# Low-rank mixer and LSTM on one core: one strided three-part sum per half and both gate tanhs first

## Chip, core and metric

The kernel runs on one core of a Trainium2 chip. The metric is the device time of the whole program in microseconds, lower is better. Engines are called TensorE (PE), its weight load (PEld), VectorE (DVE), ScalarE (ACT), GpSimd (POOL) and SyncE (SP).

## The reference

Input is x (8 sequences, 1024 time steps, 512 features) and a condition (8 x 512). A first layer derives low-rank factors from the condition and adds a gelu mixer to x; it needs no order in time. The second is an LSTM over the 1024 time steps with a residual, and it starts from the condition:

```python
xz = jnp.einsum('ntd,dk->ntk', x, Wx) + b
c0 = jnp.zeros_like(h0)
def step(carry, xz_t):
    prev_h, prev_c = carry
    z = xz_t + prev_h @ Wh
    ai, af, ao, ag = jnp.split(z, 4, axis=1)
    i, f, o = jax.nn.sigmoid(ai), jax.nn.sigmoid(af), jax.nn.sigmoid(ao)
    next_c = f * prev_c + i * jnp.tanh(ag)
    next_h = o * jnp.tanh(next_c)
    return ((next_h, next_c), next_h)
```

Hidden size is 512, so z has 2048 columns for each of the 8 sequences.

## The kernel before

A set-up phase (some 230 us) loads weights, computes the low-rank factors and scales Wh into two fp16 tensors, `wh_hi` and `wh_lo`, so that fp16 matmuls give nearly fp32 results. The state h is held as fp16 too, in a high and a low part (`h_st`, 16 columns: 8 sequences high, 8 low). Then a loop of 32 blocks (`Fori`) runs 32 written-out time steps each. Beside step t of block n, TensorE also computes a slice of the projection of block n+1 (`project`, L731) and of the mixer of block n+2 (`mix`), and the output of an earlier block is turned and stored.

In a step the 512 hidden features are cut into two halves, 0 and 1, each with its own PSUM bank, semaphores and buffers. For one half the work is: TensorE multiplies h by Wh (`recur`, L749), four column groups at a time; VectorE transposes the bank into lanes (`to_lanes`, L877), which gives for each of 8 chunks of gate columns 8 values of the high part, 8 of the low part and 16 unused; VectorE adds the projected input `xc` to the high part (`add_projection`, L882, into `u`) and the low part to that (`add_low`, L887, into `z`); ScalarE takes tanh of the gates (L845, into `gt`; the sigmoids come from tanh of half the argument) and rescales the output gate (L848, into `os`); VectorE forms the products for the cell (`cell_parts`, L893) and the new cell (`new_cell`, L900); ScalarE takes its tanh (L851, `tc`); VectorE forms h as fp16 and as fp32 (`new_h`, L908 and L909) and the low part of h (`h_rest`, L916). TensorE starts the next step's matmuls with the first two chunks of h when half 0 is ready (24 matmuls), and takes the last two chunks when half 1 is ready. GpSimd copies h into a history (`keep_h`, L642).

The order of each engine's work is the order of the program text. VectorE's: transpose 0, u0, z0, transpose 1, parts0, u1, cell0, z1, h0 (two instructions), parts1, rest0, cell1, h1 (two), rest1. ScalarE's: the copy of the projected input of this step into `xc` (`xz_step`, L809), mixer and projection evacuations of the step, then for half 0 gate tanh, output gate, cell tanh, then the same for half 1. Every dependence is a semaphore; one is waited on by VectorE before the first transpose for `xc`, and it is incremented by L809.

Of the kernel before, what the change touches and what calls it, by code (L numbers as in the profile page):

```python
# [23 lines left out]
def lowrank_mixer_then_lstm(nc, x, cond, base_up, base_down, ln_gamma, ln_beta, W1, bias1,  # L24
# [35 lines left out]
    with ExitStack() as ctx:  # L60
        def sb(name, shape, dt):
            return ctx.enter_context(nc.sbuf_tensor(name, shape, dt))
# [458 lines left out]
        y_t = take(P, P)  # L521
        y_n = [take(P, D) for _ in range(TT)]
        h_st = sb("h_st", [P, 2, KC, 2 * NB], F16)
        zt = [sb(f"zt{i}", [P, 8, 32], F32) for i in range(2)]
        u = [sb(f"u{i}", [P, 8, NB], F32) for i in range(2)]
        z = [sb(f"z{i}", [P, 8, NB], F32) for i in range(2)]
        gt = [sb(f"gt{i}", [P, 10, NB], F32) for i in range(2)]
        os_ = [sb(f"os{i}", [P, 2, NB], F32) for i in range(2)]
        parts = [sb(f"parts{i}", [P, 4, NB], F32) for i in range(2)]
        cell2 = [g[:, 8:10, :] for g in gt]  # L530
        xc = sb("xc", [P, NCB, NB], F32)
        hc = sb("hc", [P, 2, KC, NB], F32)
        tc = [sb(f"tc{i}", [P, 2, NB], F32) for i in range(2)]

# [3 lines left out]
        state_ok = sem("state_ok")  # L538
        z_ps = pair("z_ps")
        zt_ok = pair("zt_ok")  # L540
        u_ok = pair("u_ok")
        z_ok = pair("z_ok")
        gt_ok = pair("gt_ok")
        parts_ok = pair("parts_ok")
# [50 lines left out]
        with nc.Block() as block:  # L595
# [188 lines left out]
            def _(act):  # L784
# [21 lines left out]
                                             bias=bias_z[:, cb:cb + 1], scale=proj_s).then_inc(proj_ok, 1)  # L806

                def xz_step(pos):
                    nc.scalar.activation(xc[:], xz[:, :, :, bass.ds(pos, 1)].rearrange("p a b t -> p a (b t)"),  # L809
                                         ACT.Copy).then_inc(xc_ok, 1)  # L810

                def take_y(n, k):
                    tt, B = k // KC, k % KC
                    act.wait_ge(y_ps, n * (TT * KC) + (k + 2))
                    if B == 0:
                        act.wait_ge(y_free[tt], n + 1)
                    nc.scalar.activation(y_n[tt].rearrange("a (q B p) -> a B q p", q=KC, B=KC)[:, B],
                                         y_bank[:, 0:P].rearrange("a (q p) -> a q p", q=KC), ACT.Copy,
                                         scale=1.0 / H_SCALE).then_inc(y_ok, 1)

                act.sem_inc(y_ok, 1)
                for s in range(MIX_END):
# [6 lines left out]
                with act.Fori(0, NBLK) as n:  # L829
                    for s in range(TB):  # L830
                        t = n * TB + s

                        if s > 0:
                            xz_step((n & 1) * TB + s)
                        else:
                            act.wait_ge(h0_in, 1)
                            xz_step((n & 1) * TB)
                        mix(n + 2, s)
                        if s % KC == KC - 1:
                            take_projection(n + 1, s // KC)  # L840
                        if s % KC == 1:
                            take_y(n, s // KC)
                        for half in range(2):
                            act.wait_ge(z_ok[half], t + 1)
                            nc.scalar.activation(gt[half][:, 0:8, :], z[half][:], ACT.Tanh, scale=gate_s).then_inc(gt_ok[half], 1)  # L845

                            act.wait_ge(gt_ok[half], t + 1)
                            nc.scalar.activation(os_[half][:], gt[half][:, 4:6, :], ACT.Copy, bias=0.5 * H_SCALE,  # L848
                                                 scale=0.5 * H_SCALE)
                            act.wait_ge(cell_ok[half], t + 1)  # L850
                            nc.scalar.activation(tc[half][:], cell2[half], ACT.Tanh, scale=0.5).then_inc(tc_ok[half], 1)  # L851
                for k in range(TT * KC):
                    take_y(NBLK, k)

# [1 line left out]
            def _(dve):  # L856
# [17 lines left out]

                def to_lanes(half, t):
                    dve.wait_ge(z_ps[half], t + 1)  # L876
                    nc.vector.transpose(zt[half][:].rearrange("p a b -> p (a b)"),  # L877
                                        z_bank[half][:, 0:256]).then_inc(zt_ok[half], 1)

                def add_projection(half, t):  # L880
                    dve.wait_ge(zt_ok[half], t + 1)
                    nc.vector.tensor_tensor(u[half][:], zt[half][:, :, 0:NB],  # L882
                                            xc[:, 8 * half:8 * half + 8, :], ALU.add).then_inc(u_ok[half], 1)

                def add_low(half, t):
                    dve.wait_ge(u_ok[half], t + 1)
                    nc.vector.tensor_tensor(z[half][:], zt[half][:, :, NB:2 * NB], u[half][:],  # L887
                                            ALU.add).then_inc(z_ok[half], 1)

                def cell_parts(half, t):  # L890
# [47 lines left out]
                with dve.Fori(0, NBLK) as n:  # L938

                    for s in range(TB):  # L940
                        t = n * TB + s
                        par = s & 1
                        mix(n + 2, s)
                        dve.wait_ge(xc_ok, t + 1)
                        dve.wait_ge(hs_ok, t + 1)
                        to_lanes(0, t)
                        add_projection(0, t)
                        add_low(0, t)
                        to_lanes(1, t)
                        cell_parts(0, t)  # L950
                        add_projection(1, t)
                        new_cell(0, t)
                        add_low(1, t)
                        new_h(0, par, t)
                        cell_parts(1, t)
                        h_rest(0, par, t)
                        new_cell(1, t)
                        new_h(1, par, t)
# [28 lines left out]
```

## Time and profile before

| | before |
|---|---|
| median of 3 runs | 4651.82 us (4648.46 to 4654.45) |
| span of the profiled execution | 4657.2 us |
| PE busy | 4121.3 us, 88% |
| DVE busy | 3071.5 us, 66%, 16731 instructions |
| ACT busy | 2017.2 us, 43%, 8239 instructions |
| POOL busy | 411.5 us, 9% |
| mean granted TensorE clock | 0.979 of full speed |

Busy time is the sum of the instructions' durations on an engine, overlaps counted once. Matmuls are pipelined and their ends are modelled, so a busy PE is not a PE at its peak. A line of the profile that ends in "[0.82 <-PE bank L749]" says that the engine sat idle 0.82 us before the instruction, until the instruction of L749 on PE that wrote `bank` released it. Line numbers are those of the kernel before.

### The profile page before, as it was taken

The page shows a single profiled execution, that of the slowest core. Times are in us where ns is not written, and L with a number is a line of the kernel's source. Part 1 is how long each engine was busy: PE and PEld are TensorE (multiplying, and loading weights), DVE is VectorE, ACT ScalarE, POOL GpSimd, SP SyncE. Part 2 cuts the span into 40 slices and gives each one's busy share as a digit, 9 for nine tenths or more (in the row PEclk, how much of TensorE's full clock was granted, in tenths as well). Part 3 has the DMA queues.
Part 4 walks back from the last instruction along what each step waited for, and adds up shares of the span by engine and source line. Part 5 has one row for each costly group of instructions (what it writes and reads, how often), then busy time and mean ns, then how long its engine had stood idle before and what let it go on. Part 6 is the DMA issues. An engine that isn't in the chain of part 4 may idle for free.

```text
span 4657.2 us, 189581 instructions
## 1 busy us (share of the span) xinstructions
PE 4121.3 (88%) x74209; PEld 2855.2 (61%) x74209; DVE 3071.5 (66%) x16731; ACT 2017.2 (43%) x8239; POOL 411.5 (9%) x1373
## 2 busy tenths in 40 slices
PE   4898888898888889888889888889988888988888
PEld 2566666666666666666666666666666666666665
DVE  3276666676666667666667666667666666766666
ACT  0144444444444444444444444444444444444444
POOL 0000000000000000000000000000000000000001
PEclk8999999999999999999999999999999999999999
DMA  9200000000000000000000000000000000000000
GB/s 303 105 10 12 12 5 12 12 12 10 12 12 6 12 12 9 12 12 5 12 12 11 11 12 8 10 12 12 10 12 12 5 12 12 9 12 12 5 12 16
DMA packets 41507, 95.17 MB, mean 20 GB/s; under 512 B 12024, under 2 KB 12024, under 8 KB 39456
## 3 DMA queue, kind: packets, MB, share of 16 engines
q1 hardware_dynamic: 37200, 77.16, 5.6%
q8 instruction: 643, 10.53, 1.0%
q0 software_dynamic: 608, 4.26, 0.4%
q14 instruction: 384, 3.15, 0.2%
q10 hardware_dynamic: 2672, 0.08, 0.0%
HBM read 64.09 MB, written 17.30 MB: 17 GB/s over the span
## 4 chain that ended last, share of the span: by engine, by line
DVE 50%; PE 31%; issue 8%; ACT 7%; DVEq 1%; POOL 0%; POOLq 0%
PE bank L749 26%; DVE zt L877 17%; DVE u L882 7%; ACT tc L851 7%; DVE parts L893 6%; DVE h_st L908 5%; DVE z L887 5%; DVE h_st L916 4%; DVE gt L900 3%; PE bank L731 3%; DVE hc L909 3%; DVEq L876 1%; PE bank L704 1%; PE bank L674 1%; PE bank L682 0%
## 5 line engine op out<-in xcount | busy, mean ns | idle before, releaser
L749 PE MATMUL bank<-wh_hi,h_st 128*16 128x256 f16 x32768 | 1951.4, 276 | 346.7 <-DVE h_st L916 255.8
L749 PE MATMUL bank<-wh_lo,h_st 128*16 128x256 f16 x32768 | 1942.2, 275 | 0.0
L877 DVE STREAM_TRANSPOSE zt<-bank 128x256 f32<-128x256 f32 x2048 | 914.4, 446 | 896.6 <-PE bank L749 896.3
L749 PEld LDWEIGHTS bank<-wh_hi,h_st 128*16 128x16 f16 x32768 | 816.9, 90 | 1073.2 <-DVE h_st L916 992.0
L731 PE MATMUL bank<-arena,wx_l 128*128 (+1 forms) x4224 | 1213.7, 410 | 106.0 <-issue 103.8
L845 ACT ACTIVATE gt<-z 128x64 f32<-128x64 f32 x2048 | 524.7, 256 | 1796.3 <-DVE z L887 1796.3
L731 PEld LDWEIGHTS bank<-arena,wx_l 128*128 128x128 f32 x4224 | 727.6, 191 | 394.4 <-issue 331.4
L749 PEld LDWEIGHTS bank<-wh_lo,h_st 128*16 128x16 f16 x32768 | 816.3, 90 | 64.4
L851 ACT ACTIVATE tc<-gt 128x16 f32<-128x16 f32 x2048 | 441.3, 215 | 462.2 <-DVE gt L900 462.2
L908 DVE TENSOR_TENSOR h_st<-os,tc 128x16 f16<-128x16 f32 x2048 | 360.1, 176 | 398.7 <-ACT tc L851 288.3
L642 POOL COPY arena<-hc 128x32 f32 x1024 | 246.0, 240 | 4011.7 <-DVE hc L909 4011.7
L887 DVE TENSOR_TENSOR z<-zt,u 128x64 f32<-128x64 f32 x2048 | 460.3, 225 | 35.2
L882 DVE TENSOR_TENSOR u<-zt,xc 128x64 f32<-128x64 f32 x2048 | 453.7, 222 | 35.2
L848 ACT ACTIVATE os<-gt 128x16 f32<-128x16 f32 x2048 | 441.3, 216 | 64.5
L809 ACT ACTIVATE xc<-arena 128x128 f32 x1024 | 423.1, 413 | 82.8 <-issue 82.2
L893 DVE SCALAR_TENSOR_TENSOR parts<-gt 128x32 f32<-128x32 f32 x2048 | 392.6, 192 | 0.0
L916 DVE TENSOR_TENSOR h_st<-hc,h_st 128x16 f16<-128x16 f32 x2048 | 352.0, 172 | 35.0
L900 DVE SCALAR_TENSOR_TENSOR gt<-parts 128x16 f32<-128x16 f32 x2048 | 351.9, 172 | 0.0
L909 DVE TENSOR_TENSOR hc<-os,tc 128x16 f32<-128x16 f32 x2048 | 347.0, 169 | 0.0
L692 PE MATMUL bank<-arena,based 128*128 128x256 f32 x1088 | 300.2, 379 | 0.0
L714 PE MATMUL bank<-arena,baseu 128*128 128x256 f32 x1088 | 300.2, 379 | 0.0
L804 ACT ACTIVATE arena<-bank,bias_z 128x256 f32 (+1 forms) x528 | 217.2, 460 | 23.6 <-PE bank L731 23.6
(109 smaller groups left out, 1601.1 us busy)
## 6 DMA issues: line engine op xcount, KB each, us to landing
arena<-in_L_cond_W_dram SPq DMA_DIRECT2D x16, 2048.0 KB, 18.2
arena<-in_x_dram SPq DMA_DIRECT2D x288, 64.0 KB, 1.9
out_dram<-arena SPq DMA_DIRECT2D x264, 64.0 KB, 1.6
arena<-in_L_cond_Wh_dram SPq DMA_DIRECT2D x4, 1024.0 KB, 20.3
arena<-in_L_cond_Wx_dram POOLq DMA_DIRECT2D x4, 1024.0 KB, 20.8
arena<-in_L_cond_W_dram SPq DMA_DIRECT2D x1, 1024.0 KB, 5.8
arena<-in_L_cond_base_up_dram SPq DMA_DIRECT2D x1, 1024.0 KB, 9.0
based<-in_L_cond_base_down_dram SPq DMA_DIRECT2D x4, 256.0 KB, 17.6
```

Source lines behind the costliest of these rows:

```text
L731: mm = nc.tensor.matmul(proj_bank[i][:, 0:TOK], wx_l[:, kb, 2 * turn + i, :], x2s[:, bass.ds((m & (XS - 1)) * KC + kb, 1), :].rearrange("p ...
L749: mm = nc.tensor.matmul(z_bank[n_half][32 * q:32 * q + 2 * NB, 0:256], h_st[:, parity, kb, :], wh_v[part][:, kb, :, q, 64 * n_half:64 * n_ ...
L845: nc.scalar.activation(gt[half][:, 0:8, :], z[half][:], ACT.Tanh, scale=gate_s).then_inc(gt_ok[half], 1)
L851: nc.scalar.activation(tc[half][:], cell2[half], ACT.Tanh, scale=0.5).then_inc(tc_ok[half], 1)
L877: nc.vector.transpose(zt[half][:].rearrange("p a b -> p (a b)"), z_bank[half][:, 0:256]).then_inc(zt_ok[half], 1)
L882: nc.vector.tensor_tensor(u[half][:], zt[half][:, :, 0:NB], xc[:, 8 * half:8 * half + 8, :], ALU.add).then_inc(u_ok[half], 1)
L887: nc.vector.tensor_tensor(z[half][:], zt[half][:, :, NB:2 * NB], u[half][:], ALU.add).then_inc(z_ok[half], 1)
L893: nc.vector.scalar_tensor_tensor(out=parts[half][:], in0=gt[half][:, 0:4, :], scalar=1.0, in1=gt[half][:, 6:10, :], op0=ALU.add, op1=ALU.m ...
L900: nc.vector.scalar_tensor_tensor(out=cell2[half], in0=parts[half][:, 2:4, :], scalar=0.5, in1=parts[half][:, 0:2, :], op0=ALU.mult, op1=AL ...
L908: nc.vector.tensor_tensor(h_st[:, 1 - par, ch, 0:NB], os_[half][:], tc[half][:], ALU.mult)
L909: nc.vector.tensor_tensor(hc[:, par, ch, :], os_[half][:], tc[half][:], ALU.mult).then_inc(h32_ok[half], 1)
L916: nc.vector.tensor_tensor(h_st[:, 1 - par, ch, NB:2 * NB], hc[:, par, ch, :], h_st[:, 1 - par, ch, 0:NB], ALU.subtract).then_inc(h_ok[half ...
```

## The change

One buffer `zs` takes the place of `xc` and the two `zt`: for each half and each of the 8 chunks it has 8 values of projected input, then the 32 that the transpose writes (8 high, 8 low, 16 unused). ScalarE writes the projected input there, in runs of 8. In place of the two additions one `tensor_reduce` with add sums the three parts, read with a step of 8 elements as the innermost axis. The wait for the projected input moves from before the first transpose to before the first sum. VectorE takes `cell_parts` of half 1 ahead of `new_h` of half 0. ScalarE takes gate tanh and output gate of both halves first, then both cell tanhs.

```diff
-        zt = [sb(f"zt{i}", [P, 8, 32], F32) for i in range(2)]
-        u = [sb(f"u{i}", [P, 8, NB], F32) for i in range(2)]
+        zs = sb("zs", [P, 2, 8, NB + 32], F32)
-        xc = sb("xc", [P, NCB, NB], F32)
...
-                    nc.scalar.activation(xc[:], xz[:, :, :, bass.ds(pos, 1)].rearrange("p a b t -> p a (b t)"),
+                    nc.scalar.activation(zs[:].rearrange("p h c k -> p (h c) k")[:, :, 0:NB],
+                                         xz[:, :, :, bass.ds(pos, 1)].rearrange("p a b t -> p a (b t)"),
                                          ACT.Copy).then_inc(xc_ok, 1)
...
+                def gates(half, t):
+
+                    act.wait_ge(z_ok[half], t + 1)
+                    nc.scalar.activation(gt[half][:, 0:8, :], z[half][:], ACT.Tanh, scale=gate_s).then_inc(gt_ok[half], 1)
+                    act.wait_ge(gt_ok[half], t + 1)
+                    nc.scalar.activation(os_[half][:], gt[half][:, 4:6, :], ACT.Copy, bias=0.5 * H_SCALE,
+                                         scale=0.5 * H_SCALE)
+
+                def cell_tanh(half, t):
+
+                    act.wait_ge(cell_ok[half], t + 1)
+                    nc.scalar.activation(tc[half][:], cell2[half], ACT.Tanh, scale=0.5).then_inc(tc_ok[half], 1)
...
-                        for half in range(2):
...
+                        gates(0, t)
+                        gates(1, t)
+                        cell_tanh(0, t)
+                        cell_tanh(1, t)
...
-                    nc.vector.transpose(zt[half][:].rearrange("p a b -> p (a b)"),
-                                        z_bank[half][:, 0:256]).then_inc(zt_ok[half], 1)
-
-                def add_projection(half, t):
+                    nc.vector.transpose(zs[:, half, :, NB:NB + 32],
+                                        z_bank[half][:, 0:256].rearrange("p (a b) -> p a b", b=32)).then_inc(zt_ok[half], 1)
+
+                def sum_parts(half, t):
+
                     dve.wait_ge(zt_ok[half], t + 1)
-                    nc.vector.tensor_tensor(u[half][:], zt[half][:, :, 0:NB],
-                                            xc[:, 8 * half:8 * half + 8, :], ALU.add).then_inc(u_ok[half], 1)
-
-                def add_low(half, t):
-                    dve.wait_ge(u_ok[half], t + 1)
-                    nc.vector.tensor_tensor(z[half][:], zt[half][:, :, NB:2 * NB], u[half][:],
+                    nc.vector.tensor_reduce(z[half][:],
+                                            zs[:, half, :, 0:3 * NB].rearrange("p c (k b) -> p c b k", k=3), AX_X,
                                             ALU.add).then_inc(z_ok[half], 1)
...
-                        dve.wait_ge(xc_ok, t + 1)
                         dve.wait_ge(hs_ok, t + 1)
                         to_lanes(0, t)
-                        add_projection(0, t)
-                        add_low(0, t)
+                        dve.wait_ge(xc_ok, t + 1)
+                        sum_parts(0, t)
                         to_lanes(1, t)
                         cell_parts(0, t)
-                        add_projection(1, t)
+                        sum_parts(1, t)
                         new_cell(0, t)
-                        add_low(1, t)
+                        cell_parts(1, t)
                         new_h(0, par, t)
-                        cell_parts(1, t)
                         h_rest(0, par, t)
                         new_cell(1, t)
                         new_h(1, par, t)
```

## Rows read from the trace of the kernel before

**Rows 1.** Page, the chain of work that ended last, by line

```profile
PE bank L749 26%; DVE zt L877 17%; DVE u L882 7%; ACT tc L851 7%; DVE parts L893 6%; DVE h_st L908 5%; DVE z L887 5%; DVE h_st L916 4%; DVE gt L900 3%; PE bank L731 3%; DVE hc L909 3%; DVEq L876 1%; PE bank L704 1%; PE bank L674 1%; PE bank L682 0%
```

**Rows 2.** Transposes L877: count, duration ns min/median/max, first and last start

```profile
L877 DVE STREAM_TRANSPOSE zt<-bank x2048: 441/449/451, 230.9 to 4642.0; 128x256 f32<-128x256 f32 x187
```

**Rows 3.** Timeline of VectorE, one step: start us, duration us, instruction, idle before

```profile
2002.69 0.45 DVE L877 STREAM_TRANSPOSE zt<-bank 128x256 f32<-128x256 f32 x1 [0.82 <-PE bank L749]
2003.18 0.22 DVE L882 TENSOR_TENSOR u<-zt,xc 128x64 f32<-128x64 f32 x1
2003.43 0.22 DVE L887 TENSOR_TENSOR z<-zt,u 128x64 f32<-128x64 f32 x1
2003.58 0.44 DVE L877 STREAM_TRANSPOSE zt<-bank 128x256 f32<-128x256 f32 x1
2003.98 0.19 DVE L893 SCALAR_TENSOR_TENSOR parts<-gt 128x32 f32<-128x32 f32 x1
2004.09 0.22 DVE L882 TENSOR_TENSOR u<-zt,xc 128x64 f32<-128x64 f32 x1
...
2004.34 0.23 DVE L887 TENSOR_TENSOR z<-zt,u 128x64 f32<-128x64 f32 x1
...
2004.89 0.19 DVE L893 SCALAR_TENSOR_TENSOR parts<-gt 128x32 f32<-128x32 f32 x1
2005.00 0.17 DVE L916 TENSOR_TENSOR h_st<-hc,h_st 128x16 f16<-128x16 f32 x1
2005.11 0.18 DVE L900 SCALAR_TENSOR_TENSOR gt<-parts 128x16 f32<-128x16 f32 x1
2005.57 0.17 DVE L908 TENSOR_TENSOR h_st<-os,tc 128x16 f16<-128x16 f32 x1 [0.28 <-ACT tc L851]
...
2005.87 0.17 DVE L916 TENSOR_TENSOR h_st<-hc,h_st 128x16 f16<-128x16 f32 x1
2006.86 0.45 DVE L877 STREAM_TRANSPOSE zt<-bank 128x256 f32<-128x256 f32 x1 [0.82 <-PE bank L749]
```

**Rows 4.** Waits: who waited for what, us in total, times, longest us

```profile
PEld bank L749 <- DVE h_st L916: 992.0, 1920, 1.4
...
PE bank L731 <- issue: 103.8, 31, 3.7
```

**Rows 5.** Timeline of ScalarE in the same step

```profile
2003.69 0.26 ACT L845 ACTIVATE gt<-z 128x64 f32<-128x64 f32 x1 [2.00 <-DVE z L887]
...
2004.42 0.21 ACT L851 ACTIVATE tc<-gt 128x16 f32<-128x16 f32 x1 [0.23 <-DVE gt L900]
2004.60 0.26 ACT L845 ACTIVATE gt<-z 128x64 f32<-128x64 f32 x1
2004.89 0.21 ACT L848 ACTIVATE os<-gt 128x16 f32<-128x16 f32 x1
2005.32 0.22 ACT L851 ACTIVATE tc<-gt 128x16 f32<-128x16 f32 x1 [0.22 <-DVE gt L900]
2005.44 0.42 ACT L809 ACTIVATE xc<-arena 128x128 f32 x1
```

**Rows 6.** Timeline of TensorE's weight loads, where the last chunks of h start

```profile
2006.10 0.10 PEld L749 LDWEIGHTS bank<-wh_hi,h_st 128*16 128x16 f16 x4 [0.33 <-DVE h_st L916]
```

**Rows 7.** Groups by line and form: count, busy us, mean or median ns

```profile
L329 DVE TENSOR_REDUCE arena<-arena 128x1 f32<-128x2048 f32 x4 | 8.9, 2280 | 11.9 <-DMA arena<-in_L_cond_Wh_dram 11.9
...
L391 DVE COPY arena<-bank 64x512 f32<-64x512 f32 x1 | 0.7, 671 | 0.0
...
L936 DVE TENSOR_TENSOR arena<-arena,h_z 128x128 f32<-128x128 f32 x1 | 0.4, 414 | 0.9 <-ACT arena L804 0.9
...
L322 DVE TENSOR_TENSOR b_c<-arena 128x64 f32<-128x64 f32 x4 | 1.1, 274 | 0.1
```

**Rows 8.** Windows: stretch, busy us per engine, granted clock; a turn, a step

```profile
2290.80:2294.30 3.50, 0.00 (x0) 0.00 (x0) 2.33 (x15) 1.33 (x6) 0.24 (x1) 0.75 0.03 7
2303.80:2308.00 4.20, 3.19 (x80) 2.12 (x72) 2.86 (x16) 1.67 (x7) 0.24 (x1) 1.00 0.02 4
```

More of the change, by code:

```diff
@@ L540, in lowrank_mixer_then_lstm @@
         zt_ok = pair("zt_ok")
-        u_ok = pair("u_ok")
         z_ok = pair("z_ok")
@@ L842, in _ @@
                             take_y(n, s // KC)
-                        for half in range(2):
[L844 to L851, printed above, removed]
+                        gates(0, t)
+                        gates(1, t)
+                        cell_tanh(0, t)
+                        cell_tanh(1, t)
                 for k in range(TT * KC):
```

## Prediction

> **What bounds the kernel now.** I read the chain that ended last first. TensorE is busy most of the span on the page, yet the chain is half VectorE, and line by line it names the recurrence: the matmuls of L749, the transpose, both additions, the cell, h [rows 1]. TensorE's mix and projection lines hold only a few per cent of it, so that work lies beside the recurrence. Then I read how regular the recurrence is. The transposes of L877 run from 230.9 to 4642.0 us, two to a step [rows 2]. One step, from the transpose of half 0 to the next one, takes 2006.86 - 2002.69 = 4.17 us [rows 3]. There are 1023 such intervals. In 31 of them TensorE stands at a turn of the loop for 103.8 us in all, waiting for its own instructions [rows 4]. The other 992 take 992 x 4.17 = 4137 us, which leaves about 8.8 us for each turn. So the time is 992 equal steps, and the question is what one step becomes.
>
> Inside the step I write offsets from its first transpose (2002.69 is 0), T for a transpose, 0 and 1 for the halves [rows 3, 5, 6]: T0 0, u0 0.49, z0 0.74, T1 0.89, gate tanh gt0 1.00, parts0 1.29, u1 1.40, z1 1.65, cell tanh tc0 1.73, gt1 1.91, parts1 and os1 2.20, rest0 (L916) 2.31, cell1 2.42, tc1 2.63, h1 2.88, rest1 3.18, TensorE starts on the last h chunks 3.41, next T0 4.17. Two things are to be seen there. T1 starts 0.15 after z0 with no idle time noted before it, so it follows VectorE and not TensorE. And cell1 starts 0.11 after rest0, with parts1 done by then: the two halves are interleaved so that each fills the other's gaps.
>
> **The sum of three parts.** Two dependent additions of 64 elements (0.22 each, start to start 0.25) become one reduction that reads 3 x 64 = 192 elements and writes 64. No row of before shows a short strided reduction, so its duration d has to be bounded. A VectorE instruction of this kind costs about 0.155 us plus a price per element: from 0.17 at 16 elements to 0.22 at 64 is 1.04 ns each [rows 3], and the long reduction takes 2280 ns for 2048 contiguous elements, 1.04 ns each above 0.15 [rows 7]. If the reduction reads one element per such step, d = 0.155 + 192 x 1.04 ns = 0.354. But its three parts lie 32 bytes apart and the innermost axis runs over them, so no two reads in sequence are neighbours. Rows with such steps are dearer: L936 adds 128 elements at 256-byte steps in 414 ns, (414 - 155) / 128 = 2.02 ns each; L322 writes 64 elements at 32-byte steps in 274 ns, (274 - 155) / 64 = 1.86 ns each [rows 7]. ScalarE shows it for reads alone: its copy L809 gathers 128 elements at 256-byte steps in 0.42 us, while its 16 and 64 contiguous ones take 0.21 and 0.26 [rows 5], some 1.8 ns against 1.0 each. At 2.02 ns the reduction takes d = 0.155 + 0.388 = 0.54. I take 0.54, because the row for the same engine with far-apart accesses is the nearest, and keep 0.34 and 0.58 as ends. Below 0.34 it would have to read more than an element per 1.04 ns, which no fp32 row of a two-input or reducing instruction does.
>
> The Trainium skill speaks on both sides here. "VectorE: DVE Perf Modes", section Mode 1x (REGULAR), says that the baseline mode gives one result a cycle even for fp32 with odd strides; by that alone the reduction would cost what the contiguous ones cost, the case B below. "Advanced Engine Details and Errata", section SBUF Cachelines, says that full rate needs at least two hits on a 16-byte line and that a new line at each access is penalised; this trace's L936 agrees with the second (2.02 ns an element against 1.04), and it would give case A.
>
> **Smaller edits on the path.** The transpose now writes runs of 32 elements into rows of 40. L391 copies 512 elements rearranged in runs of 32 in 671 ns [rows 7], which is 0.14 us and 1.04 ns each, the contiguous price, so I take nothing; if it cost a tenth of a transpose it would be 0.04 twice. ScalarE's copy of the projected input now writes runs of 8: it ends 0.42 after 2005.44, that is 2005.86, and is first needed by the sum after the transpose of 2006.86 [rows 3, 5], so 1.4 us cover it and even a doubled copy is hidden. The wait for it moves from before T0 to before the first sum; T1 and all behind it on VectorE queue behind that wait, but it has long been satisfied, and nothing is gained either, since T0 waits for TensorE [rows 3]. No DMA and no SyncE or GpSimd instruction moves.
>
> **The new order, which is what costs.** On ScalarE tc0 now stands behind gt1 and os1. On VectorE parts1 moves ahead of h0, while cell1 stays behind h0, its fp32 copy and rest0. Step by step, with the start-to-start times of before:
> - sum0 at 0.49; gt0 at 0.49 + d + 0.035; T1 at 0.49 + d - 0.08 (the next instruction starts some 0.08 before one ends: 2003.43 + 0.22 against 2003.58). In A that is 0.95, later than today's 0.89, so half 1's matmuls are done; in B it is 0.76, and if they were not, it could wait until 0.89 at most, 0.13.
> - parts0 = gt0 + 0.29. sum1 is 0.11 behind parts0: 0.925 + d, just later than T1 + 0.49 = 0.90 + d.
> - gt1 = sum1 + d + 0.035 = 0.96 + 2d; os1 0.29 later (2004.60 to 2004.89); tc0 0.12 behind os1, as the copy stands behind tc1 (2005.32 to 2005.44) [rows 5]. So tc0 = gt1 + 0.41 = 1.37 + 2d, against 1.73 now. cell0 is done well before.
> - h0 0.25 later, rest0 0.30 later (as tc1, h1, rest1: 2005.32, 2005.57, 2005.87) [rows 3, 5], cell1 0.11 later, tc1 0.21, h1 0.25, rest1 0.30, next T0 0.99 (2005.87 to 2006.86).
> The step is 1.37 + 0.25 + 0.30 + 0.11 + 0.21 + 0.25 + 0.30 + 0.99 + 2d = **3.78 + 2d**. It equals today's 4.17 at d = 0.195, less than one of the additions that are removed (0.22). With d = 0.54 the step is 4.86, +0.69. TensorE does not come in between: rest1 follows rest0 by 0.87 as now (2005.00 to 2005.87), and at that spacing it already waits 0.33 for the last chunks [rows 6].
>
> At the 31 turns TensorE stands 3.35 us on average and then has its own backlog before the next recurrence, so 0.69 more on the other engines is hidden; if not, it is 31 x 0.69 = 21 us more. The last step has its tail, so 993 x 0.69 = 685 us. Against the profiled execution's span of 4657.2 that is 5342; the median of the three runs, 4651.8, is 5.4 lower, so I predict **5337 us**.
>
> **Rivals.**
> - **A, the forecast**: reads at 2.02 ns an element; d from 0.50 to 0.58 gives steps of 4.78 to 4.94 and 5258 to 5417 us, up to 5438 with the turns. Chance 0.61.
> - **B, the stride is free**: d = 0.354, step 4.49, 993 x 0.32 = 316, so 4968 us; 4940 with d = 0.34. For it: runs of reductions at 1.04 ns, and that L322 and L936 also write far apart, so their price may be the write's. Against it: ScalarE's read-only row. Chance 0.32.
> - **C, TensorE's granted clock falls**: it stands idle longer in each step. Now it is 1.00 in a step, but it read 0.75 on average over an idle 3.50 us of a turn [rows 8], and 0.5 of full speed is 1.2 GHz. If that happened in every step the 0.76 from the last chunks to T0 could double: up to 993 x 0.76 = 755 on top of A, about 6090 us. Against it: the idle stretches of a step stay below about 2.1 us (the longest wait for h now, 1.4 [rows 4], plus 0.7), far less than that turn's. Chance 0.04.
> - **D, the other side, not slower**: what sets the step is half 1 alone, and tc0 coming late costs nothing. Then only gt1 counts: with d = 0.354 it comes at 1.67 instead of 1.91, 0.24 earlier, 993 x 0.24 = 238 us less, 4414 us. cell1 follows gt1 by 0.51 if only half 1 counts (2004.60 to 2005.11) and tc0 by 0.25 + 0.30 + 0.11 = 0.66 through h0 and rest0; so D decides where tc0 starts at least 0.15 before gt1, as it does today by 0.18. In the new order tc0 starts 0.41 after gt1, since ScalarE takes its instructions in the order of the program, so VectorE would hold cell1 back in any case. It would need an engine that lets cell1 pass h0. Chance 0.02.
> - **E, it does not do what it says**: the reduction reads more than one element per 1.04 ns and costs no more than about 0.2, so that the late tc0 just eats what the sums gave: within 10 us of 4652. Chance 0.01.
>
> **How the numbers follow.** A and B are one mechanism with two prices; together 0.93. A range that holds 8 in 10 must reach from B to A: 4940 to 5430. About 0.2%, 9 us, is what a measurement of this kernel can tell from no change. Slower by more: A, B and C, 0.97. Faster: D, 0.02. Within: E, 0.01.
>
> **What the profile after would show.** One TENSOR_REDUCE line of 128x64 from 128x192, x2048: mean near 540 ns is A, near 350 is B. ScalarE's timeline: gt0, os0, gt1, os1, tc0, tc1, with tc0 0.12 after os1. Among the waits, VectorE's h0 (L908) should wait for tc in both halves, 2048 times instead of 1024. T0 to T0 should be 3.78 + 2d whatever d is; if it is not, the order was read wrong. The granted clock in a step should stay 1.00. The forecast is wrong if d is off, or if cell1 does not start right behind rest0.

## The result and the profile after

The changed kernel takes **4990.3 us** (median of 4, 4989.7 to 4991.5) against 4651.2 before: ratio 1.0729, 95% interval 1.0714 to 1.0744. It is slower by 339 us. I had forecast 5337 with a range of 4940 to 5430; the measured time is rival B's (4968), not the forecast's.

The page of the changed kernel: span, busy time, the chain by line, and the groups that changed. They answer to [rows 1] and [rows 2].

```profile
span 4988.7 us, 188557 instructions
PE 4125.9 (83%) x74209; PEld 2851.2 (57%) x74209; DVE 3062.3 (61%) x14683; ACT 1946.6 (39%) x8239; POOL 413.3 (8%) x1373
...
PE bank L746 31%; DVE zs L883 16%; DVE z L889 13%; ACT gt L822 5%; ACT os L824 4%; DVE h_st L919 4%; DVE h_st L911 3%; DVE parts L896 3%; ACT tc L830 2%; DVE hc L912 2%; PE bank L728 2%; PE bank L671 1%; DVEq L888 0%; DVEq L882 0%; PE bank L711 0%
...
L889 DVE TENSOR_REDUCE z<-zs 128x64 f32<-128x192 f32 x2048 | 759.6, 371 | 105.6
```

VectorE is no busier than before, with 2048 instructions fewer: two additions of 0.22 became one sum of 0.371. ScalarE's gate tanh (L822) and output gate (L824) are now on the chain; neither is among the lines of [rows 1]. There is also a new wait: h now waits for the cell tanh 2048 times, in both halves, where it was 1024.

```profile
DVE h_st L911 <- ACT tc L830: 452.5, 2048, 0.3
```

One step of the changed kernel, VectorE's timeline, to be laid beside [rows 3]:

```profile
1148.51 0.45 DVE L883 STREAM_TRANSPOSE zs<-bank 128x256 f32<-128x256 f32 x1 [0.79 <-PE bank L746]
1149.07 0.38 DVE L889 TENSOR_REDUCE z<-zs 128x64 f32<-128x192 f32 x1
1149.36 0.44 DVE L883 STREAM_TRANSPOSE zs<-bank 128x256 f32<-128x256 f32 x1
...
1149.87 0.37 DVE L889 TENSOR_REDUCE z<-zs 128x64 f32<-128x192 f32 x1
...
1150.56 0.19 DVE L896 SCALAR_TENSOR_TENSOR parts<-gt 128x32 f32<-128x32 f32 x1 [0.24 <-ACT gt L822]
1150.91 0.18 DVE L911 TENSOR_TENSOR h_st<-os,tc 128x16 f16<-128x16 f32 x1 [0.16 <-ACT tc L830]
...
1151.21 0.18 DVE L919 TENSOR_TENSOR h_st<-hc,h_st 128x16 f16<-128x16 f32 x1
1151.30 0.17 DVE L903 SCALAR_TENSOR_TENSOR gt<-parts 128x16 f32<-128x16 f32 x1
...
1152.05 0.18 DVE L919 TENSOR_TENSOR h_st<-hc,h_st 128x16 f16<-128x16 f32 x1
1153.02 0.45 DVE L883 STREAM_TRANSPOSE zs<-bank 128x256 f32<-128x256 f32 x1 [0.79 <-PE bank L746]
```

And ScalarE's, beside [rows 5]:

```profile
1150.28 0.26 ACT L822 ACTIVATE gt<-z 128x64 f32<-128x64 f32 x1 [0.30 <-DVE z L889]
1150.56 0.22 ACT L824 ACTIVATE os<-gt 128x16 f32<-128x16 f32 x1
1150.68 0.20 ACT L830 ACTIVATE tc<-gt 128x16 f32<-128x16 f32 x1
```

Gate tanh 1 comes at 1.77 of the step (1150.28 - 1148.51), 0.14 earlier than before. But cell tanh 0 comes at 2.17, 0.44 later, 0.12 behind the output gate of half 1; low part 0 of h at 2.70, 0.39 later; and cell 1, whose parts have been ready since 2.24 or so, starts at 2.79, 0.09 behind that low part. The step is 4.51 us here, 4.50 in the mean, against 4.17.

One more thing is new in the step, and the timelines above do not list it, as a wait is not counted as work: an instruction of its own on VectorE, ahead of the first sum. The chain in order of time shows it between the transpose of 1148.51 and the sum of 1149.07 ("issue" is time for which the profile shows no wait):

```profile
1149.00 0.02 DVEq L888
1149.02 0.04 issue
```

The first sum now waits for two semaphores, the transpose's and the moved one for the projected input, and such an instruction stands only where there is more than one (L888 has 1024, one for the two sums of a step). It starts at 0.49 of the step, where the addition used to start, and the sum follows 0.07 later, at 0.56. In return the wait ahead of the first transpose, for two semaphores instead of three, is shorter: from its start to the transpose's it is 0.06 us (1148.45 to 1148.51) where it was 0.09 (2002.60 to 2002.69). In the mean of the regular steps it is 0.064 more there and 0.028 less here, so the moved wait costs about 0.036 us a step net, 36 us over 993 steps; that is an estimate, as no run has the sum with the wait left where it was.

**Where the 331.5 us between the two spans lie** (4988.7 - 4657.2), from the starts of the first transposes of all steps. Of the 1023 intervals, 960 went from 4.175 to 4.500 in the mean, which is 312 us. The eighth step of each of the 32 blocks takes 4.86, another 32 x 0.68 = 22. The 31 turns of the loop fell from 8.68 to 8.59, -3. Start and tail: +0.6.

### The profile page after: what moved, and what is told of

Read it like the earlier page. It is cut to its first block, busy times and chain, and to the rows that moved or that the text cites. A ratio compares the mean times of both kernels' runs of the same rounds, so it can differ in the third digit from the quotient of the medians.

```text
span 4988.7 us, 188557 instructions
## 1 busy us (share of the span) xinstructions
PE 4125.9 (83%) x74209; PEld 2851.2 (57%) x74209; DVE 3062.3 (61%) x14683; ACT 1946.6 (39%) x8239; POOL 413.3 (8%) x1373
## 4 chain that ended last, share of the span: by engine, by line
DVE 42%; PE 34%; ACT 12%; issue 8%; DVEq 1%; POOL 0%; POOLq 0%
PE bank L746 31%; DVE zs L883 16%; DVE z L889 13%; ACT gt L822 5%; ACT os L824 4%; DVE h_st L919 4%; DVE h_st L911 3%; DVE parts L896 3%; ACT tc L830 2%; DVE hc L912 2%; PE bank L728 2%; PE bank L671 1%; DVEq L888 0%; DVEq L882 0%; PE bank L711 0%
## 5 line engine op out<-in xcount | busy, mean ns | idle before, releaser
L883 DVE STREAM_TRANSPOSE zs<-bank 128x256 f32<-128x256 f32 x2048 | 909.4, 444 | 855.2 <-PE bank L746 854.8
L822 ACT ACTIVATE gt<-z 128x64 f32<-128x64 f32 x2048 | 524.6, 256 | 2033.3 <-DVE z L889 2033.3
L889 DVE TENSOR_REDUCE z<-zs 128x64 f32<-128x192 f32 x2048 | 759.6, 371 | 105.6
L830 ACT ACTIVATE tc<-gt 128x16 f32<-128x16 f32 x2048 | 424.1, 207 | 635.9 <-DVE gt L903 635.9
L824 ACT ACTIVATE os<-gt 128x16 f32<-128x16 f32 x2048 | 441.7, 216 | 64.4
L806 ACT ACTIVATE zs<-arena 128x128 f32 x1024 | 424.2, 414 | 81.4 <-issue 80.8
L903 DVE SCALAR_TENSOR_TENSOR gt<-parts 128x16 f32<-128x16 f32 x2048 | 339.9, 166 | 0.0
L711 PEld LDWEIGHTS bank<-arena,baseu 128*128 128x128 f32 x1088 | 206.6, 190 | 28.4 <-issue 0.4
```

The lines of the kernel that those rows point to most:

```text
L711: nc.tensor.matmul(mix_out(10 + B)[:, 0:TOK], baseu[:, term, B * P:(B + 1) * P], midT[:, term, :], start=(term == 0), stop=False)
L883: nc.vector.transpose(zs[:, half, :, NB:NB + 32], z_bank[half][:, 0:256].rearrange("p (a b) -> p a b", b=32)).then_inc(zt_ok[half], 1)
L889: nc.vector.tensor_reduce(z[half][:], zs[:, half, :, 0:3 * NB].rearrange("p c (k b) -> p c b k", k=3), AX_X, ALU.add).then_inc(z_ok[half], 1)
```

## Experiments

Offsets are again from the first transpose of a step. Ratios are to the kernel before, timed on the same chip.

### The two parts apart

The order alone, with both additions kept:

```diff
-                        add_low(1, t)
-                        new_h(0, par, t)
-                        cell_parts(1, t)
+                        add_low(1, t)
+                        cell_parts(1, t)
+                        new_h(0, par, t)
...
+                        gates(0, t)
+                        gates(1, t)
+                        cell_tanh(0, t)
+                        cell_tanh(1, t)
```

> The kernel before with its two additions kept, and only the new order of VectorE (cell parts of half 1 ahead of h of half 0) and of ScalarE (both gate tanhs and output gates, then both cell tanhs). Theory 1 (the order is what costs, the sum gives some of it back): gate tanh 1 stays at 1.91 us of the step, cell tanh 0 goes 0.41 behind it to 2.32, and everything after follows; the step is 4.72 us instead of 4.17, so about 4651 + 993 x 0.55 = 5197 us, slower than the changed kernel. Rival (the reduction is what costs, the order is harmless or helps): at or below 4651 us.

Measured: 5149 us, ratio 1.1065 (1.1047 to 1.1084); step 4.68. Its ScalarE:

```profile
2047.62 0.26 ACT L824 ACTIVATE gt<-z 128x64 f32<-128x64 f32 x1 [0.40 <-DVE z L895]
...
2048.03 0.20 ACT L832 ACTIVATE tc<-gt 128x16 f32<-128x16 f32 x1
```

The step began at 2045.70, so gate tanh 1 is at 1.92, where it was before, and cell tanh 0 at 2.33. The order costs more alone than the whole change does, though 48 us less than the 5197 expected: h of half 0 and cell 1 each follow 0.02 sooner than taken. Its first addition starts at 0.48 of the step and its wait ahead of the transpose takes 0.09, as before, so the new order is not what moved these in the changed kernel.

The sum, with its layout and the moved wait, in the old order of both engines:

```diff
-                        gates(1, t)
-                        cell_tanh(0, t)
+                        cell_tanh(0, t)
+                        gates(1, t)
...
-                        cell_parts(1, t)
                         new_h(0, par, t)
+                        cell_parts(1, t)
```

> The changed kernel with both engines' old order, so that only the three-part sum (and its layout) is new. Theory 1: transpose 0.85, sum of half 1 at 1.36, gate tanh 1 is held behind cell tanh 0 (cell 0 stands behind the sum of half 1), so it comes at 1.97 instead of 1.91; the step is 4.22 to 4.28 us, 4700 to 4760 us. Rival (the reduction alone makes the 339 us): about 4990 us. Second rival (the sum alone is a gain, since it saves VectorE an instruction): below 4640 us.

Measured: 4707 us, ratio 1.0112 (1.0095 to 1.0129); step 4.20, at the low end of what was expected. Its ScalarE, in a step that began at 2043.80:

```profile
2045.64 0.21 ACT L830 ACTIVATE tc<-gt 128x16 f32<-128x16 f32 x1 [0.38 <-DVE gt L903]
2045.76 0.24 ACT L822 ACTIVATE gt<-z 128x64 f32<-128x64 f32 x1
```

Cell tanh 0 is at 1.84, late by 0.11, because cell 0 stands behind the longer sum of half 1; gate tanh 1 stands behind it and comes at 1.96, though its input has been ready for some 0.2 us. So the sum is no gain in the old order. Of the 61 us between the profiled spans only 31 lie in the regular steps, about what the moved wait is estimated at; 13 lie in the eighth steps, 14 in the turns of the loop and 4 ahead of the first step.

The four together, step in us:

| | old order | new order |
|---|---|---|
| two additions | 4.17 | 4.68 |
| one sum, wait moved | 4.20 | 4.50 |

The order costs 0.51 with the additions and 0.30 with the sum; the sum with the moved wait costs 0.03 in the old order and gives 0.18 back in the new one, where gate tanh 1, which stands behind both sums, is on the chain. The wait's 0.036 is in both figures: without it the sum would by that estimate cost nothing in the old order and give 0.21 in the new one.

### Which engine's order

ScalarE's old order alone, VectorE's as changed:

```diff
                         gates(0, t)
-                        gates(1, t)
                         cell_tanh(0, t)
+                        gates(1, t)
                         cell_tanh(1, t)
```

> The changed kernel with ScalarE's old order alone; VectorE keeps the changed one. Theory 1 (both engines' orders hold half 1 behind half 0): cell tanh 0 comes at 1.84 of the step instead of 2.17, but gate tanh 1 now waits behind it, 1.97 instead of 1.76, and on VectorE h 0 waits behind cell parts 1 (2.26): low part 0 at 2.66, cell 1 at 2.76 against 2.79; step 4.45 to 4.48 us, about 4950 us. Rival (ScalarE's order alone is the fault): the step falls to that of the sum alone, 4.20, about 4707 us.

Measured: 4922 us, ratio 1.0566 (1.0548 to 1.0583); step 4.44. VectorE of a step that began at 2041.24:

```profile
2043.47 0.19 DVE L896 SCALAR_TENSOR_TENSOR parts<-gt 128x32 f32<-128x32 f32 x1 [0.43 <-ACT gt L822]
2043.58 0.17 DVE L911 TENSOR_TENSOR h_st<-os,tc 128x16 f16<-128x16 f32 x1
```

Cell tanh 0 is back at 1.84, and VectorE could form h of half 0 at about 2.09; it waits in parts of half 1 until 2.23 and h follows at 2.34. VectorE's new order alone is enough to hold half 0 behind half 1: undoing ScalarE's gains only 0.06 of the 0.30 us. ScalarE's new order with VectorE's old one was not run, so what it costs by itself is not shown.

One move on VectorE, cell 1 ahead of h of half 0:

```diff
                         cell_parts(1, t)
+                        new_cell(1, t)
                         new_h(0, par, t)
                         h_rest(0, par, t)
-                        new_cell(1, t)
```

> The changed kernel with one move: VectorE computes cell 1 before h of half 0; ScalarE's order stays. Theory 1: cell 1 at 2.27 instead of 2.79, so half 1's h is ready at about 3.13 instead of 3.53; but the low part of half 0 stays at 2.70, and TensorE's first 24 matmuls become the limit (low part 0 + 1.61, as the run with another interleaving showed: 2.46 and 4.07): step 4.30 us, about 4800 us. Rival (the step hangs on half 1 alone): step 4.08 to 4.10, about 4590 us.

Measured: 4806 us, ratio 1.0316 (1.0290 to 1.0340); step 4.32. Half 1's low part of h now starts at 3.08 instead of 3.54 (2044.85 and 2041.77 in its timeline), 0.46 earlier, yet the step fell only by 0.18. TensorE shows why: its weight loads wait for h only once in the step, for half 0's.

```profile
2044.70 0.10 PEld L746 LDWEIGHTS bank<-wh_hi,h_st 128*16 128x16 f16 x4 [1.30 <-DVE h_st L919]
```

Its 24 matmuls on half 0's chunks run until half 1's are long ready, so half 0 sets the step: its low part at 2.70 + 1.62 = 4.32. The rival, a step that hangs on half 1 alone, is out, and rival D with it.

### An order that gains

Cell tanh 0 between gate tanh 1 and its output gate, and cell 1 between h and the low part of half 0:

```diff
-                        gates(1, t)
-                        cell_tanh(0, t)
+                        gate_tanh(1, t)
+                        cell_tanh(0, t)
+                        out_gate(1, t)
                         cell_tanh(1, t)
...
                         cell_parts(1, t)
                         new_h(0, par, t)
-                        h_rest(0, par, t)
                         new_cell(1, t)
+                        h_rest(0, par, t)
```

> The changed kernel with another order. ScalarE: gate tanh 0, output gate 0, gate tanh 1, cell tanh 0, output gate 1, cell tanh 1. VectorE: as changed, but cell 1 between h of half 0 and its low part. Theory 1 (the cost is that cell tanh 0 stands behind output gate 1 and cell 1 behind the low part of h): cell tanh 0 at 1.90, low part 0 at 2.45, cell 1 at 2.34, low part 1 at 3.10; TensorE's 24 first matmuls then become the limit (2.45 + 0.22 + 0.67 + 0.75 = 4.09); step 4.07 to 4.12 us, 4550 to 4600 us, faster than both kernels. Rival (the reduction itself costs the time): hardly below 4990 us.

Measured: **4558 us, ratio 0.9794 (0.9778 to 0.9811)**; step 4.07. Its timelines, from the step that began at 2045.61:

```profile
2047.37 0.26 ACT L829 ACTIVATE gt<-z 128x64 f32<-128x64 f32 x1 [0.29 <-DVE z L900]
2047.54 0.20 ACT L839 ACTIVATE tc<-gt 128x16 f32<-128x16 f32 x1
2047.66 0.22 ACT L833 ACTIVATE os<-gt 128x16 f32<-128x16 f32 x1
```

```profile
2047.77 0.17 DVE L922 TENSOR_TENSOR h_st<-os,tc 128x16 f16<-128x16 f32 x1
...
2047.95 0.17 DVE L914 SCALAR_TENSOR_TENSOR gt<-parts 128x16 f32<-128x16 f32 x1
2048.07 0.17 DVE L930 TENSOR_TENSOR h_st<-hc,h_st 128x16 f16<-128x16 f32 x1
```

Cell tanh 0 fits into the 0.29 between gate tanh 1 and output gate 1, so nothing of half 1 waits for it. VectorE runs without a gap from the parts of half 1 (2047.66) to the low part of half 0, which starts at 2.46. The same reduction that came with a loss of 7% is part of a gain of 2%.

The same interleaving with the two additions, and the wait for the projected input where it was:

> The two additions of before with the interleaving that was fastest with the sum (cell tanh 0 between gate tanh 1 and output gate 1; cell 1 before the low part of half 0). Theory 1: gate tanh 1 at 1.91, cell tanh 0 at 2.08, low part 0 at 2.62, TensorE the limit: step 4.23 to 4.27, 4715 to 4750 us, so slower than before, and the sum is worth 0.16 to 0.2 us a step in this order. Rival (the interleaving is the whole gain, the sum does nothing): about 4560 us.

Measured: 4727 us, ratio 1.0146 (1.0129 to 1.0163); step 4.25. In this order the sum, with the moved wait in it, is worth 0.18 us a step, and as built it takes both to gain: each alone is slower than the kernel before.

TensorE takes only half 0's matmuls when half 0's h is ready:

```diff
                         recur(par, 0, (0, 1), start=True)
-                        recur(par, 1, (0,), start=True)
                         pe.wait_ge(h_ok[1], t + 1)
                         recur(par, 0, (2, 3), stop=True).then_inc(z_ps[0], 1)
+                        recur(par, 1, (0,), start=True)
                         recur(par, 1, (1,))
```

> The fastest interleaving so far, and TensorE takes only half 0's 16 matmuls with the first two chunks of h; half 1's 8 follow after half 0's last. If TensorE's 24 first matmuls are the limit there (0.05 us a step): the step becomes low part 1 (3.08) + 0.97 = 4.05 us instead of 4.07, less up to 0.02 for a later transpose of half 1: 4535 to 4558 us. If the limit is VectorE and ScalarE alone: the same 4558 us or a little more.

Measured: 4549 us, ratio 0.9770 (0.9749 to 0.9792); step 4.04, as the first case had it. TensorE's wait for half 1's h is back, which the kernel with 24 matmuls has no longer:

```profile
2045.25 0.10 PEld L746 LDWEIGHTS bank<-wh_hi,h_st 128*16 128x16 f16 x4 [0.30 <-DVE h_st L930]
```

The step is shorter, but the two ratios' intervals overlap and the runs were not side by side, so that this version beats the one above in whole time is not shown. Both beat both kernels.

### What a far-apart read costs

The disputed term was the price of an element in the sum. First in place: the sum reads its 192 elements in the order in which they lie.

```diff
-                                            zs[:, half, :, 0:3 * NB].rearrange("p c (k b) -> p c b k", k=3), AX_X,
+                                            zs[:, half, :, 0:3 * NB].rearrange("p c (b k) -> p c b k", k=3), AX_X,
```

> The changed kernel, but the sum reads its 192 elements in the order in which they lie (it sums three neighbours, so the gates are fed other numbers and the output is not the reference's); the count of elements and the order of all work stay. If distance costs 19 ns in a reduction (354 against 373): gate tanh 0 0.02 and gate tanh 1 0.04 earlier, step 4.46, 4950 to 4960 us. If the distance cost as the forecast had it, the reduction would fall by 190 ns.

Measured: 4941 us, ratio 1.0606 (1.0589 to 1.0624); step 4.455. The reduction's median duration is 350 ns:

```profile
L889 DVE TENSOR_REDUCE z<-zs x2048: 343/350/355, 233.2 to 4922.6; 128x64 f32<-128x192 f32 x187
```

So the order of reads costs some 22 ns, not 190. But then why does L936 take 414 [rows 7]? Three kernels measured single instructions behind the last step of the kernel before.

> The kernel before, with nine more VectorE instructions behind its last step, four times each, on buffers that are free by then; they add nothing to the output. Six additions of 128 elements: contiguous; one input read at 32-byte steps; one input read at 256-byte steps; output written at 32-byte steps; output written at 256-byte steps; read and written at 256-byte steps. Three reductions from 192 to 64: parts side by side; parts 32 bytes apart as in the change; parts 256 bytes apart. If the far-apart price of L936 (414 ns) is the write's: contiguous and both reads near 290 ns, writes near 400. If it is the read's beyond some distance: 256-byte reads near 400, 32-byte reads near 290. By the reading on which the forecast stood (every far-apart access costs 2 ns) both reads would be near 400. Reductions: 355 for the first, 371 for the second in either case; the third tells whether distance matters.

Durations min/median/max of four each: additions of 128 contiguous (L974), one input at 32 bytes (L976) and at 256 (L978), output at 32 (L980) and at 256 (L982), both at 256 (L984); reductions contiguous (L986) and as in the change (L988).

```profile
L974 DVE TENSOR_TENSOR arena<-arena x4: 291/318/345, 4636.3 to 4647.9; 128x128 f32<-128x128 f32 x4
L976 DVE TENSOR_TENSOR arena<-arena x4: 382/426/542, 4636.7 to 4648.2; 128x128 f32<-128x128 f32 x4
L978 DVE TENSOR_TENSOR arena<-arena x4: 370/370/372, 4637.3 to 4648.6; 128x128 f32<-128x128 f32 x4
L980 DVE TENSOR_TENSOR arena<-arena x4: 387/390/481, 4637.7 to 4649.0; 128x128 f32<-128x128 f32 x4
L982 DVE TENSOR_TENSOR arena<-arena x4: 372/374/413, 4638.1 to 4649.5; 128x128 f32<-128x128 f32 x4
L984 DVE TENSOR_TENSOR arena<-arena x4: 416/417/629, 4638.5 to 4649.9; 128x128 f32<-128x128 f32 x4
L986 DVE TENSOR_REDUCE arena<-arena x4: 353/354/354, 4639.0 to 4650.3; 128x64 f32<-128x192 f32 x4
L988 DVE TENSOR_REDUCE arena<-arena x4: 373/374/379, 4639.4 to 4650.7; 128x64 f32<-128x192 f32 x4
```

Far-apart reads do cost an addition some 80 to 95 ns over 128 elements, and far-apart writes as much; a read and a write together cost 125. That answers for L936, which reads an input and writes at 256-byte steps: its 414 is this 416. The reduction of the change pays 20. Its third form, parts 256 bytes apart, has a mean of 372: the distance is not it. GpSimd and ScalarE still work in this stretch, which may be what widens some of the ranges; I compare the lowest values.

> The kernel before with twelve other VectorE instructions behind its last step, four times each; they add nothing to the output. Additions of 64 and of 256 elements, contiguous and with one input at 32-byte steps; one of 128 with both inputs at 32-byte steps; copies of 128 contiguous and at 32-byte steps, a multiplication by a constant at 32-byte steps; reductions of 384 elements contiguous and with parts 32 bytes apart, to 128; reductions of 384 to 8, contiguous and every element 32 bytes from the last. If a far-apart input costs an addition per element: 0.04 more at 64, 0.18 more at 256; if it is a fixed price: 0.09 both. If a reduction reads far-apart elements at full rate: 0.02 more at most for all three; if the 0.02 at 192 is a price per element, 0.04 at 384.

From this kernel: reductions of 384 elements to 128, contiguous (L990) and with parts 32 bytes apart (L992), and of 384 to 8, each element 32 bytes from the last (L994); contiguous, that one takes 553 (L996).

```profile
L990 DVE TENSOR_REDUCE arena<-arena x4: 552/554/554, 4651.3 to 4668.6; 128x128 f32<-128x384 f32 x4
L992 DVE TENSOR_REDUCE arena<-arena x4: 593/593/594, 4651.9 to 4669.2; 128x128 f32<-128x384 f32 x4
L994 DVE TENSOR_REDUCE arena<-arena x4: 839/839/843, 4652.5 to 4669.9; 128x8 f32<-128x384 f32 x4
```

A reduction does pay, 286 ns over 384 elements, when each element lies alone; it pays 40 when three parts are read in turn. The price is per element: additions with one far-apart input took 42 ns more at 64 elements (266 against 224) and 186 more at 256 (610 against 424). Two far-apart inputs cost an addition of 128 no more than one (386 against 382). A copy of 128 rose only from 226 to 274, 0.38 ns an element. The third kernel tells the two kinds of access apart: three parts 4096 bytes apart, the neighbour within a part 4, 8, 16 or 32 bytes on.

> The kernel before with eight VectorE instructions behind its last step, four times each, which add nothing to the output. Four reductions from 192 to 64 whose three parts are 4096 bytes apart, so that no two reads in sequence are near each other; the neighbour within a part is 4, 8, 16 or 32 bytes on. Two additions of 128 with one input at 8- and at 16-byte steps. Two reductions from 384 to 8 at 8- and 16-byte steps. Theory (it is not the jump between two reads in sequence that costs, but that each element needs a short block of memory of its own; three parts whose neighbours are read within the next few reads are free): reductions near 0.37 at 4 bytes, and rising with the step within a part to about 0.50 at 16 or 32; additions 0.29 at 8 bytes and 0.37 to 0.38 at 16; long reductions 0.55 at 8 and up to 0.84 at 16. Rival (a reduction of short groups hides its reads whatever they are): all four reductions near 0.37.

In this order, then the addition at 8 and 16 bytes, and the long reduction at 8 and 16 bytes:

```profile
L974 DVE TENSOR_REDUCE arena<-arena x4: 372/373/373, 4647.3 to 4659.7; 128x64 f32<-128x192 f32 x4
L976 DVE TENSOR_REDUCE arena<-arena x4: 430/432/432, 4647.7 to 4660.1; 128x64 f32<-128x192 f32 x4
L978 DVE TENSOR_REDUCE arena<-arena x4: 499/499/506, 4648.1 to 4660.5; 128x64 f32<-128x192 f32 x4
L980 DVE TENSOR_REDUCE arena<-arena x4: 491/492/496, 4648.7 to 4661.1; 128x64 f32<-128x192 f32 x4
L982 DVE TENSOR_TENSOR arena<-arena x4: 291/293/293, 4649.2 to 4661.6; 128x128 f32<-128x128 f32 x4
L984 DVE TENSOR_TENSOR arena<-arena x4: 377/378/383, 4649.5 to 4661.9; 128x128 f32<-128x128 f32 x4
L986 DVE TENSOR_REDUCE arena<-arena x4: 552/553/553, 4650.0 to 4662.3; 128x8 f32<-128x384 f32 x4
L988 DVE TENSOR_REDUCE arena<-arena x4: 824/826/830, 4650.6 to 4662.9; 128x8 f32<-128x384 f32 x4
```

The values come where the theory had them, and the rival is out. Jumping between three places is nearly free as long as each place is read on at the next address (373, wherever the parts lie). With one element for every 16 bytes within a part the same reduction takes 499, which is 0.75 ns an element above the 354 of a fully contiguous one; at 32 bytes no more. A single stream at 8 bytes is free and at 16 is not. So what costs most is that a stretch of 16 bytes gives only one element, not that two reads in sequence lie apart. One value asks for more: at 8 bytes within a part every 16 bytes still give two elements, and the reduction of three parts pays 59 ns (432 against 373) where the single stream pays nothing. Why is open. The change's sum takes eight neighbours from each part.

### The long eighth step

Every kernel with the sum so far, and none with the additions, has one step in each block that is 0.36 longer, the eighth (the two fastest have also a seventeenth that is 0.12 to 0.15 longer). In the changed kernel TensorE's last matmuls for it come at their usual distance (1157.11, 0.34 behind the first of their sixteen), and VectorE's wait for them, L882, ends in time; then the transpose comes 0.40 behind it instead of 0.04:

```profile
1157.45 0.02 DVEq L882
1157.47 0.40 issue
1157.87 0.46 DVE zs L883
```

The other thing that this transpose waits for, GpSimd's copy of h, had ended by 1156.99. So VectorE stands there between two of its own instructions. Eight small memsets ahead of VectorE's loop:

> The changed kernel with eight small memsets on VectorE ahead of the loop, which move every later instruction of VectorE by eight places. In the kernels with the sum one step of each block, the eighth, takes 0.36 us more, and no engine has more work there. If that is VectorE waiting for its own instructions at a fixed place of the program: the long step moves, vanishes or changes size (by up to 32 x 0.36 = 12 us in all). If it hangs on what the other engines do in the eighth step: it stays where it is, 4990 us.

Measured: 4992 us, ratio 1.0723 (1.0696 to 1.0750): nothing in sum. But the eighth step is 4.50 again, and the first one behind the turn is 4.94 in the mean where it was 4.54, up to 5.6. There the sum comes late behind VectorE's own wait, by the same 0.4 in most blocks:

```profile
1124.91 0.02 DVEq L889
1124.93 0.41 issue
1125.34 0.37 DVE z L890
```

So the long step is tied to a place in VectorE's program and not to the work of the eighth step, and it costs 32 x 0.36 = 12 us in all. That VectorE waits there for its own instructions to be brought in is the likely reading; no row names it. Nor does the place move by eight instructions: counted over all that the trace records of VectorE, the late instruction stands 138 behind the block's first transpose in the changed kernel and 2 behind it here, which with the eight ahead is 128 places earlier in the program. The Trainium skill ("Advanced Engine Details and Errata", section ISA Cache) gives an instruction cache of two lines with 256 instructions each; places 128 apart are no confirmation of that size.

## Why the prediction missed

- **What bounds the kernel, 992 equal steps**: right. 960 of the 1023 intervals moved together, and all experiments are read from one step.
- **The new order, step = 3.78 + 2d**: right in form and nearly in size. With the measured d = 0.371 it gives 4.52, and 4.50 was measured. Cell tanh 0 starts 0.12 behind output gate 1 and cell 1 behind low part 0, as written. That it comes out 0.02 apart is in part luck, as small misses offset each other: the sum starts 0.56 behind its transpose where I took the addition's 0.49, since the moved wait puts an instruction between them, while h of half 0 follows its cell tanh in 0.23, cell 1 its low part in 0.09 and the next transpose the last low part in 0.97, each 0.02 less than taken.
- **The price of the sum, d = 0.54**: this is the step that failed. I took 2.02 ns an element from L936, because no two reads of the sum in sequence are neighbours. Measured were 371 ns, that is (371 - 155) / 192 = 1.13 ns. L936 reads one element out of every 256 bytes, and writes so too; the sum reads all eight of a run, only in turn with two other runs, and writes contiguously. The runs with single instructions showed that this, and not the jump, sets the price. The term was worth 2 x 0.17 x 993 = 336 us of the forecast, and 5337 - 336 = 5001 is within 11 us of what came; the rest is the long eighth steps (+12) and the small terms above (some -24).
- **Rival B, d = 0.354**: this is what happened, 4968 forecast and 4990 measured, the sum 17 ns dearer than in it and the eighth steps 12 us on top, the small terms above against them. I had 0.32 on it and 0.61 on A. Its argument, that the price of L322 and L936 may be the write's, is wrong all the same: reads cost an addition as much as writes.
- **The smaller edits at nothing**: two hold, one does not. The transpose into rows of 40 is 444 ns in the mean against 446 (its median is 449 in both, [rows 2]), and the copy of the projected input 414 against 413. The moved wait does show: I wrote that it had long been satisfied and so cost nothing. It is satisfied, but a second semaphore ahead of the sum is an instruction of its own (L888), 0.07 us there against 0.03 saved ahead of the transpose. The term was small, 36 us by the estimate above, and the other small terms hid it.
- **The turns at nothing**: right, 8.59 against 8.68. That VectorE itself might stand still once inside a block I had not considered.
- **TensorE's clock**: 1.00 from 1153.02 to 1157.52 in the changed kernel, as in [rows 8], with longer waits in it; rival C did not happen.
- **The Trainium skill's two rules**: "VectorE: DVE Perf Modes", section Mode 1x (REGULAR), by which even fp32 with odd strides gives a result a cycle, is near the truth for the sum (1.13 ns an element against 1.04) and not for an addition at 16-byte steps (378 against 293 ns). "Advanced Engine Details and Errata", section SBUF Cachelines, agrees with the single streams in its 16 bytes and in its two hits: at 8-byte steps nothing is paid. With three parts read in turn its penalty for a new line at each access hardly comes (373 against 354 ns), as if the second hit might come three reads later; but at 8-byte steps within a part 59 ns are paid in spite of two hits.

## What to carry to other kernels

Where two halves are interleaved on two in-order engines, an operation pulled ahead holds back everything of the other half behind it; write out the offsets of one step for both halves and check each engine's order against them, since a shorter instruction can be worth nothing in one order (+0.03 us here) and 0.18 us in another. Moving a wait that is long satisfied is not free on a bound engine: count the semaphores that each instruction waits for, and look for wait instructions of their own in the chain. For a strided read ask how many elements each 16 bytes give before the access moves on for good, not how far apart two reads in sequence are. When a row is used as a price, compare its access pattern with the new one element by element.

## What was not expected of the hardware

- A VectorE reduction of fp32 costs the same as an addition per element read: 353 ns for 192 contiguous and 552 for 384, 1.04 ns each.
- A far-apart access costs a reduction 0.75 ns an element (839 against 553 at 384) and an addition 0.6 to 0.75, whether read or written; two far-apart inputs cost no more than one (386 against 382 at 128), a read and a write together half as much again (125 ns against some 80), and a copy pays only 0.38 an element.
- A second semaphore ahead of a VectorE instruction is a wait instruction of its own and puts some 0.065 us between two dependent instructions, even when it is long satisfied: 0.56 against 0.49 from transpose to sum, in all kernels with the sum.
- VectorE can lose 0.36 us at a fixed place of a long loop body; eight instructions more ahead of the loop moved it by 128 places of the program.
